# Causal attention in a long one-core kernel: masking of the transposed scores on GpSimd, and the order of the work within a unit

**Profile.** How to read it: one execution, slowest core, us unless ns; L and a number is a source line. 1 busy time by engine, 2 the same in 40 slices (tenths; PEclk the granted TensorE clock), 3 DMA queues, 4 the chain that set the end, 5 groups by cost and what they waited for, 6 DMA issues and landing times. The chain is left out here.

```text
span 3430.1 us, 50391 instructions
## 1 busy us (share of the span) xinstructions
PE 2551.4 (74%) x14867; PEld 1518.8 (44%) x14955; DVE 2218.2 (65%) x3718; ACT 1619.7 (47%) x3287; POOL 1218.7 (36%) x864
## 2 busy tenths in 40 slices
PE   5778517777777777736735998998999996529994
PEld 2333207777777777633311333333333332426672
DVE  6666439999999999164445776776777771432222
ACT  3333346667676764132210666666666666301220
POOL 0101116777777777333550222222221322250003
PEclk9999758989999999768865999999999998759997
DMA  3333345565656553412232010110110100431113
GB/s 126 113 123 113 125 90 103 120 124 115 130 112 127 110 116 78 132 45 99 92 114 78 4 54 11 50 52 9 53 50 9 54 6 5 144 136 35 34 32 109
DMA packets 233420, 277.18 MB, mean 81 GB/s; under 512 B 26176, under 2 KB 180416, under 8 KB 228256
## 3 DMA queue, kind: packets, MB, share of 16 engines
q1 hardware_dynamic: 224400, 257.87, 28.7%
q0 software_dynamic: 8848, 17.18, 1.6%
HBM read 179.03 MB, written 95.95 MB: 80 GB/s over the span
## 5 line engine op out<-in xcount | busy, mean ns | idle before, releaser
L1471 DVE TENSOR_REDUCE at_pmx<-at_p 128x1 f32<-128x512 f32 (+3 forms) x1280 | 724.9, 607 | 297.9 <-PE at_p L1327 149.8
L856 POOL TENSOR_TENSOR sc_ring<-sc_ring,sc_ct 128x1024 f32<-128x1024 f32 x256 | 559.8, 2187 | 332.8 <-DVE sc_ring L780 332.8
L1450 ACT ACTIVATE at_p<-at_p 128x1024 f32<-128x1024 f32 (+3 forms) x640 | 543.7, 893 | 271.0 <-PE at_p L1393 147.4
L809 DVE TENSOR_TENSOR_SCAN sc_ring<-sc_ring,sc_inp 128x1088 f32<-128x1088 f32 x256 | 615.7, 2405 | 0.0
L678 PE MATMUL sc_py<-sc_ring,sc_ident 128*128 128x128 f32 x4096 | 564.3, 296 | 4.1 <-POOL sc_ring L856 4.1
L1327 PE MATMUL at_p<-at_k,at_q 96*128 96x512 bf16 (+3 forms) x1280 | 431.9, 366 | 147.2 <-DMA at_v<-scr_v 72.8
L678 PEld LDWEIGHTS sc_py<-sc_ring,sc_ident 128*128 128x128 f32 x4096 | 526.9, 207 | 4.8 <-POOL sc_ring L856 4.3
L724 ACT ACTIVATE sc_ring<-sc_dl,sc_decay 128x256 f32<-128x256 f32 x1024 | 446.2, 500 | 36.6 <-DVE sc_decay L817 33.1
L662 PE MATMUL sc_inp<-sc_diag,sc_ut 96*128 96x272 bf16 (+4 forms) x1536 | 183.3, 257 | 277.5 <-DVE sc_ring L809 248.1
L1327 PEld LDWEIGHTS at_p<-at_k,at_q 96*128 96x128 bf16 x1280 | 115.5, 97 | 538.4 <-DVE at_pmx L1471 418.2
L1389 PE MATMUL at_p<-at_q,at_k 128*128 128x512 bf16 (+3 forms) x1193 | 337.2, 348 | 14.1 <-ACT at_p L1450 9.0
(11 more groups left out here) (231 smaller groups left out, 3500.8 us busy)
## 6 DMA issues: line engine op xcount, KB each, us to landing
sc_ct<-scr_ct SPq DMA_DIRECT2D x32, 1024.0 KB, 7.1
sc_ut<-scr_ut SPq DMA_DIRECT2D x192, 128.0 KB, 5.5
sc_diag<-scr_dg SPq DMA_DIRECT2D x192, 68.0 KB, 5.2
scr_ut<-pj_ut SPq DMA_DIRECT2D x24, 512.0 KB, 3.8
scr_zs<-pj_zs SPq DMA_DIRECT2D x8, 1024.0 KB, 4.5
scr_xc<-pj_xc SPq DMA_DIRECT2D x8, 1024.0 KB, 4.9
scr_dl<-pj_dl SPq DMA_DIRECT2D x8, 1024.0 KB, 4.6
sc_dl<-scr_dl SPq DMA_DIRECT2D x16, 512.0 KB, 8.7
```

The source lines that it names most:

```text
L809: dve.tensor_tensor_scan(flat, flat, inp[b][:, 0:WS], 0.0, ALU.mult, ALU.add).then_inc(scan_done, 1)
L856: pool.tensor_tensor(g, g, own, ALU.mult).then_inc(c_done, 1)
L1450: act.activation(pt[n % 2][:, 2 * s:2 * s + 2, dk * P:], p2[s][:, :, dk * P:], ACT.Exp, scale=float(HD) ** -0.5).then_inc(e_done, 1)
L1471: dve.tensor_reduce(pmx[:, qb % 2, a, j, kc:kc + 1], p1[j % 2][:, 0:width], AX.X, ALU.max)\
```

**Timings so far.**

| what | value |
|---|---|
| median of 3 runs | 3432.93 us (3431.56 to 3438.51) |
| the profiled execution's own time | 3431.84 us |
| its span | 3430.1 us |
| attention, first score matmul to the last of the values | about 1829 to 2892 us of the span |
| first 51 us of it (scores only): PE busy, DVE busy, granted clock | 42.49 us, 44.03 us, 0.50 |
| 126 us of its middle (2257 to 2383): PE, DVE, ACT, POOL busy | 116.00, 93.24, 84.42, 33.22 us |
| granted clock in that stretch | 1.00 |
| DMA share from 1785 to 1829 | 0.20 to 0.34 |

**Task.**

```python
q = apply_rope(q); k = apply_rope(k)
scores = jnp.einsum('bhqd,bhkd->bhqk', q, k) / np.sqrt(HEAD_DIM)
causal = jnp.tril(jnp.ones((t, t), dtype=bool))
scores = jnp.where(causal, scores, -jnp.inf)
attn = jax.nn.softmax(scores, axis=-1)
out = jnp.einsum('bhqk,bhkd->bhqd', attn, v).transpose(0, 2, 1, 3).reshape(b, t, D_MODEL)
```

**Change tried.** The transposed scores get no mask matmuls: GpSimd sets the forbidden part of the exponentials to zero (`affine_select`) in the 16 diagonal units, in four `at_p` buffers where there were two. The values run two units behind and stand between scores 1 and 2, and transposed pair 1 between scores 2 and 3. The four ScalarE copies of the maxima and the three of the reciprocal are spread over two units each. The spreading matmuls of sums and maxima stand at the end of fixed units. `ob`, `den` and `rec` have two buffers. The first group is loaded in two pieces (512 columns, then the rest), the queries by SyncE and the keys by ScalarE.

```diff
-    LAG = 21
-    LEAD = NU - LAG
+    LEAD = 19
+    LAG = NU - LEAD
+    PIECES = ((0, BLK), (BLK, L))
+    maxima_at = {6: (0, 2), 21: (0, 3), 26: (1, 0), 34: (1, 1)}
+    sums_at = {3: (-1, 3), 9: (0, 0), 15: (0, 1), 29: (0, 2)}
...
         @block.gpsimd
+            def mask(g, n):
+                qb, kt = units[n]
+                dk = kt - SUB * qb
+                pool.wait_ge(e_done, (g * NU + n) * 2 + 2 + E_AHEAD)
+                pool.sem_inc(to_mask, 1)
+                own = pt[n % PTS][:, :, dk * P:(dk + 1) * P]
+                pool.affine_select(own, own, [[0, HQ], [1, P]], ALU.is_ge, 0.0, 0, -1).then_inc(masked, 1)
+            def normalize(g, qb):
+                k = g * QB + qb
+                u = qb % 2
+                pool.wait_ge(rec_done, k + 1)
...
...
+            for g in range(G):
+                for n in range(NU):
+                    if n in cut_no:
+                        mask(g, n)
+                    if n in sums_at:
+                        back, qb = sums_at[n]
+                        if g + back >= 0:
+                            normalize(g + back, qb)
...
         @block.tensor
             def values(g, p, n):
+                if n in cut_no:
+                    pe.wait_ge(masked, g * ND + cut_no[n] + 1)
+                else:
+                    pe.wait_ge(e_done, (g * NU + n) * 2 + 2 + E_AHEAD)
...
+            def body(g, p, new, more, m):
+                for n in range(NU):
...
+                    if ahead:
+                        scores(*first, 0)
+                    if kt == 0:
+                        maxima_read(g, qb)
+                    transposed(g, p, n, 0)
+                    if ahead:
+                        scores(*first, 1)
+                    if follows:
+                        values(*behind)
+                    if ahead:
+                        scores(*first, 2)
+                    transposed(g, p, n, 1)
+                    if ahead:
+                        scores(*first, 3)
+                    if n == 3 and not new:
+                        maxima_read(g, 1)
+                        sums(g - 1, 3)
...
+                    if n == 9:
+                        maxima_read(g, 2)
+                        sums(g, 0)
...
         @block.scalar
+            load_heads(act, 0, PIECES[0], 0, "k", first_in[0])
+            load_heads(act, 0, PIECES[1], 0, "k", first_in[1])
...
+                        for back in (1, 2):
+                            if n - back in maxima_at:
+                                mg, mqb = maxima_at[n - back]
+                                if more or mg == 0:
+                                    maximum_out(g + mg, p if mg == 0 else 1 - p, mqb, 2 * (back - 1) + s)
+                            if n - back in sums_at and not (back == 2 and s == 1):
+                                sg, sqb = sums_at[n - back]
+                                if not (new and sg):
+                                    reciprocal(g + sg, sqb, 2 * (back - 1) + s)
```

More of the change, by code:

```diff
@@ L1219, in attention @@
     msp = sb("at_msp", [P, 2, SUB, HQ, 32], BF16)
-    pt = [sb(f"at_p{u}", [P, HQ, BLK]) for u in range(2)]
-    ob, den, lnd, rec, first, error, lack = (sb(f"at_{n}", [P, BLK]) for n in "ob den lnd rec first error lack".split())
+    PTS = 4
+    pt = [sb(f"at_p{u}", [P, HQ, BLK]) for u in range(PTS)]
+    ob, den, rec = ([sb(f"at_{n}{u}", [P, BLK]) for u in range(2)] for n in "ob den rec".split())
+    lnd, first, error, lack = (sb(f"at_{n}", [P, BLK]) for n in "lnd first error lack".split())
     on = [sb(f"at_on{u}", [P, BLK]) for u in range(2)]
@@ L1227, in attention @@
     (consts, s1_mm, mx_done, cut, s_lo, t_mm, t_out, s2_mm, e_done, pv_mm, ob_done, b_mm, den_done, rec_done,
-     newton, on_done) = (
-        sem(f"at_{n}") for n in "consts s1 mx cut s_lo t_mm t_out s2 e pv ob b_mm den rec newton on".split())
+     newton, on_done, masked, to_mask, zeroed) = (
+        sem(f"at_{n}") for n in "consts s1 mx cut s_lo t_mm t_out s2 e pv ob b_mm den rec newton on masked "
+                                "to_mask zeroed".split())
     ones_in, zeros_in = ([sem(f"at_{n}{p}") for p in range(2)] for n in ("ones", "zeros"))
     q_in = [sem(f"at_q_in{p}") for p in range(2)]
+    first_in = [sem(f"at_first_in{c}") for c in range(2)]
     on_st = [sem(f"at_on_st{u}") for u in range(2)]
@@ L1237, in attention @@
     last_of = {qb: SUB * (qb + 1) * (qb + 2) // 2 - 1 for qb in range(QB)}
-    LAG = 21
-    LEAD = NU - LAG
+    LEAD = 19
+    LAG = NU - LEAD
     LOAD = (HQ * 6 + 1) * 16
[L1242 to L1251, removed]
+    ND = SUB * QB
@@ L1253, in groups @@
+    cut_no = {n: kt for n, (qb, kt) in enumerate(units) if kt >= SUB * qb}
+    E_AHEAD, S1_AHEAD, FREE = 2, 2, 2
+    PV_AHEAD = PTS
+    PIECES = ((0, BLK), (BLK, L))
+    maxima_at = {6: (0, 2), 21: (0, 3), 26: (1, 0), 34: (1, 1)}
+    sums_at = {3: (-1, 3), 9: (0, 0), 15: (0, 1), 29: (0, 2)}
+    take_at = {(last_of[qb] + 2) % NU: (-1 if qb == QB - 1 else 0, qb) for qb in range(QB)}
     def groups(body):
         def of(eng):
+            body(0, 0, True, True, 0)
             with eng.Fori(0, G // 2 - 1) as m:
-                for p in range(2):
-                    body(2 * m + p, p, m, True)
@@ L1259, in of, with load_heads @@
-            for p in range(2):
-                body(G - 2 + p, p, G // 2 - 1, p == 0)
+                body(2 * m + 1, 1, False, True, m)
+                body(2 * m + 2, 0, False, True, m + 1)
+            body(G - 1, 1, False, False, G // 2 - 1)
         return of
     with nc.Block() as block:
+        def load_heads(eng, g, cols, into, which, done):
+            b, hq = divmod(g, NH // HQ)
+            at = slice(b * L + cols[0], b * L + cols[1])
+            here = slice(*cols)
+            for j in range(HQ):
+                rows = slice(hq * (HQ * HD) + j * HD, hq * (HQ * HD) + (j + 1) * HD)
+                for s, r in enumerate((0, 3, 5)):
+                    part = slice(r * HD, (r + 3 - s) * HD)
+                    if "q" in which:
+                        eng.dma_start(qs[into][j][part, here],
+                                      scr["qs"][s, rows, at].unsqueeze(0).broadcast_to([3 - s, HD, cols[1] - cols[0]]))\
+                           .then_inc(done, 16)
+                    if "k" in which:
+                        eng.dma_start(ks[into][j][part, here], scr["ks"][0:3 - s, rows, at]).then_inc(done, 16)
@@ L1265, in _, with load_values @@
+        def load_values(eng, g, into, done):
+            b, hq = divmod(g, NH // HQ)
+            eng.dma_start(vs[into][:], scr["v"][b * L:(b + 1) * L, hq * HQ:(hq + 1) * HQ, :]
+                          .rearrange("(t p) h c -> p t h c", p=P)).then_inc(done, 16)
         @block.sync
@@ L1268, in _ @@
                 sp.dma_start(tile[:], w[name]).then_inc(consts, 16)
[L1269 to L1286, removed]
@@ L1288, in _ @@
+            for c, cols in enumerate(PIECES):
+                load_heads(sp, 0, cols, 0, "q", first_in[c])
+            load_values(sp, 0, 0, first_in[1])
+            for g in range(1, G):
+                if g >= 2:
+                    sp.wait_ge(pv_mm, (g - 1) * NU + PV_AHEAD)
+                load_heads(sp, g, (0, L), g % 2, "qk", q_in[g % 2])
+                load_values(sp, g, g % 2, q_in[g % 2])
         @block.gpsimd
         def _(pool):
-            for p in range(2):
-                for j in range(HQ):
-                    pool.memset(qs[p][j][P - 32:P, :], 0.0).then_inc(zeros_in[p], 1)
@@ L1293, in _ @@
-            pool.sem_inc(on_done, FREE)
[L1294 to L1314, removed]
@@ new lines, in mask @@
+            def mask(g, n):
[9 more added lines that the diff above has]
+                pool.wait_ge(rec_done, k + 1)
+                pool.wait_ge(on_st[u], (g * (QB // 2) + qb // 2) * (HQ * 16))
+                for x, (o, i0, i1, op) in enumerate(((first, ob[u], rec[u], ALU.mult), (error, den[u], rec[u], ALU.mult),
+                                                     (lack, first, error, ALU.mult),
+                                                     (error, first, lack, ALU.subtract))):
+                    if x >= 2:
+                        pool.wait_ge(newton, 4 * k + x)
+                    pool.tensor_tensor(o[:], i0[:], i1[:], op).then_inc(newton, 1)
+                pool.wait_ge(newton, 4 * k + 4)
+                pool.tensor_tensor(on[u][:], first[:], error[:], ALU.add).then_inc(on_done, 1)
+                pool.wait_ge(on_done, k + 1 + FREE)
+                for j in range(HQ):
+                    pool.dma_start(scr["at"][bass.ds((g % (NH // HQ)) * (HQ * HD) + j * HD, HD),
+                                             bass.ds((g // (NH // HQ)) * L + qb * BLK, BLK)],
+                                   on[u][32 * j:32 * j + HD, :]).then_inc(on_st[u], 16)
@@ new lines, in _ @@
+            for j in range(HQ):
+                pool.memset(qs[0][j][P - 32:P, :], 0.0).then_inc(zeros_in[0], 1)
+            for j in range(HQ):
```

(201 more changed lines are left out.)

**Estimate beforehand.** A loop between TensorE and VectorE was taken to set the attention's pace; 3433 us less 68 removed, plus 68 for TensorE standing behind GpSimd, plus 10 for clock, gave 3443 us, between 3398 and 3485 us.

**Effect.** Slower: a run takes 1.4% more time than it did.

The changed kernel takes 3484.41 us (median of 4 runs, 3476.56 to 3486.14), the kernel before 3432.24 us (3428.85 to 3438.51). The ratio is 1.0145, with a 95% interval of 1.0124 to 1.0167: slower by 52 us.

A forecast was written before the change was run, and what follows sets the result against it.

The forecast's parts named there:

- The pause: In each group GpSimd's normalization of block 0 delays mask 10; TensorE stands still about 8.5 us, 68 us added.
- lost clock: The granted clock, 1.00 in the loop before, may fall in such a standstill of TensorE: 10 us added.
- Full units stay at 3.15 us: Attention loop between TensorE and VectorE: same matmuls between score 1 and score 3, so a full unit keeps its 3.15 us.
- What is removed, 68 us: Savings from mask matmuls, sums, group end with spread ScalarE copies, and first load: together about 68 us less.
- The mask matmuls: On TensorE, 102 us busy, half of them in slack; removing them was estimated to save 27 us on the loop.
- The first load: It held TensorE for 73 us; two queues and a small first piece were expected to save 17 us.
- sums behind score 3: Sums took 36 us between the values and score 3; put behind score 3, about half hides: 14 us saved.
- the end of a group: Changes at the end of a group, counted together with the spread ScalarE copies: perhaps 10 us saved.
- the spread ScalarE copies: ScalarE copies spread over units, counted together with the end of a group: perhaps 10 us saved.

**Why the prediction was right, and where it was off.**

The forecast was slower, 3443 us (3398 to 3485); measured were 3484 us, at the upper edge. The main cause of the outcome was named ahead and is shown: GpSimd runs in program order, the changed kernel puts the normalization of block 0 between the masks of units 9 and 10, and in each of the 8 groups TensorE and VectorE stand until it is done. With each normalization moved two units later in GpSimd's program, so that the masks of units 10 and 11 come before it, and nothing else changed, the kernel took 3408.3 instead of 3484.4 us. The pause, with the clock lost behind it, is worth 76 us; without it the change would have been 25 us faster than the kernel before.

That the time stayed in the range, 0.6 us inside its edge, was luck. Two costs that the forecast did not have, and masks and a load that gave less than thought, add up to some 58 us; the other gains in the loop came out about 15 us larger than forecast and took part of it back.

- **The pause.** Forecast: 8.5 us in each group, 68 us, and 10 us for lost clock. Measured: VectorE idle for 8.1 us (65 us in 8 groups), the first 6 us of work behind it at a granted clock of 0.50, 76 us together. With the four stores of the finished block moved behind the two masks the pause was 5.75 us and the kernel took 3461.8 us. This step was right in cause, place and size.
- **Full units stay at 3.15 us, since the order keeps the matmuls between two scores.** Right: 3.15 us from values to values in the changed kernel.
- **What is removed, 68 us: this step failed in size.** Without the pause the changed kernel was only 25 us faster than before. The mask matmuls were put at 27 us on the loop; with them back on TensorE (and no masks on GpSimd) the kernel took 3413.9 us, 5.5 us more than with GpSimd's masks and no pause. Compared between groups with the same granted clock it is an estimated 12 us in 8 groups, still less than half of the 27 us. The first load was put at 17 us less; from the attention's first DMA to its first transposed matmul it is 92.9 us instead of 104.1 us, 11 us less. What the forecast had at 24 us (sums behind score 3, the end of a group, the spread ScalarE copies) is what remains of the 55.5 us that the best variant (masks first, block 2's normalization late, the old order) gains over the kernel before: 55.5 - 5.5 - 11 = 39 us, more than thought. This figure is a remainder, and its parts were not isolated. The traces show only that it lies in the loop: from the first value matmul to the last the best variant takes 963.5 us, where the kernel before takes 1006.0 us.
- **Not in the sum: GpSimd holding up VectorE, 21.5 us.** The change moves block 2's normalization onto the instant in which VectorE splits the next group's maxima into three bfloat16 parts. Two instructions of 0.20 and 0.18 us took 0.99 and 1.29 us. With the pause gone and that normalization started only after the split, the kernel took 3386.8 instead of 3408.3 us: 13 us are the two instructions' own, most of the rest is the clock that fell behind them.
- **Not in the sum: the new order itself, 9 us.** The forecast counted the matmuls between two scores and found them equal, but not that the first values of a block now stand earlier and wait for ScalarE's copy of `at_po` (10.0 us in 31 waits). With the old order, and without the pause and that collision, the kernel took 3377.7 us, against 3386.8 us. The old order also spares VectorE's cast a hold of 0.43 us by a mask in each group, 3.4 us in all, so how the 9 us divide is open.

So the 41 us between forecast and measurement divide as follows: 21.5 for the masks (27 less 5.5), 6 for the load, 21.5 for the collision and 9 for the order, less 15 for the remainder and 2 for the pause. That it adds up proves nothing, since the remainder was formed to close it.

**What to carry to other kernels.**

When work that an inner loop waits for is given to an in-order engine, read that engine's program line by line: an item that waits for something late, and then takes long, delays every item behind it, however idle the engine is (GpSimd was busy for 37% of the span). Put the short, urgent item first. Busy time taken from an engine is worth only what stood between two releases of the loop: taking 102 us of mask matmuls off TensorE brought 5.5 us net. And look at what a moved operation now runs beside, not only at what it waits for.

**What the runs showed of the hardware.**

- GpSimd's `tensor_tensor` on SBUF (1.27 us) held up a tiny VectorE cast and subtraction until it ended: 0.99 and 1.29 us instead of 0.20 and 0.18. A 0.64 us mask on GpSimd made the same cast take 0.63 us. VectorE's reductions took as long beside the same GpSimd operations as without them: 0.69 us for 512 columns from PSUM, and 0.19 us for a small one from SBUF (the one at 2115.49, with GpSimd busy from 2115.37). The Trainium skill, SBUF — State Buffer, "Who interferes with whom", says that the two engines share one pair of ports, which is an exclusive lock held for the whole instruction, that a VectorE copy or cast in a two-port mode and an operation with two SBUF inputs need it, and that `tensor_reduce` never contends. The trace agrees as far as it goes: the cast and the subtraction (two SBUF inputs) ended 0.04 to 0.07 us behind the GpSimd operation, and no reduction was held. It does not show the ports, nor in which mode the cast ran.
- The price of such a hold is more than its own time. In the changed kernel the 1.9 us were followed by a granted clock of 0.62 over 4 us. Without the pause, removing them gave 1.8 and 1.9 us in the two groups whose clock had held and 3.1 to 3.3 us in three whose clock had fallen, and 21.5 us in all.
- Behind a pause of 8.1 us the first 5.9 us of work ran at 0.50, behind one of 5.75 us the first 5.2 us.
- `affine_select` in place on four 128 x 128 float32 blocks took 0.64 us on GpSimd, half of the 1.27 us of a `tensor_tensor` of the same size.
